# Target flags and block masks stored as bf16 in the first stage, GpSimd unrolled, coefficients loaded in 2000-byte pieces

### Which function is being tuned?

```python
h = relu(layernorm(x))
for r in 0..3 (edge type of 5):   # messages to dst, mean per relation, 32 columns each
    msg = (h @ Ws[r] + bs[r])[src] * (et5 == r);  agg = segment_sum(msg, dst) / max(deg_r, 1)
x1 = x + concat(agg)
h = relu(layernorm(x1))
for layer in (1, 2):              # relational layer, 16 relations, 8 bases
    W = einsum('rb,bio->rio', comp, v);  m = (h @ W)[src, et16] / count(et16, dst)
    h = h_dst_sum(m) + h @ root + bias
    h = leaky_relu(layernorm(h) * g + b, 0.1)
out = x1 + h
```

### Which lines change?

In P, DVE writes the flag "same target as the edge before" and the relation masks as bf16, and SyncE stores them in DRAM; in A they are loaded (broadcast over partitions) in place of target and type indices, and DVE's two comparisons per pass go away. GpSimd's loops are unrolled: its indirect DMAs read the index tiles directly, with no copies, and twelve groups of look-ups go ahead of A. The root weights, biases and norms are loaded from ScalarE's queue, only they are centred at the start, and the 8 bases of both layers are centred between A and B. The coefficients lie in DRAM as 16 rows of 12500, so a load brings eight pieces of 2000 bytes per partition where it was one run of 16000. The load of x1 in C is split in two.

```diff
-        coef_dram = dram("coef_dram", [NG * R1 * GE])
+        cont_dram = dram("cont_dram", [1, E], BF16)
+        mask_dram = dram("mask_dram", [BLK, E], BF16)
+        coef_dram = dram("coef_dram", [R1, E])
...
         def coefs_of(i, r0, n):
-            return coef_dram[bass.ds(i * (R1 * GE) + r0 * GE, n * GE)]
+            return coef_dram[r0:r0 + n, bass.ds(i * GE, GE)]
...
-            for l, (root, v) in enumerate(((root1, v1), (root2, v2))):
-                sp.dma_start(wt[:, l, 0, :], root).then_inc(ld_w, 16)
-                sp.dma_start(wt[:, l, 1:9, :], v.rearrange("b i o -> i b o")).then_inc(ld_w, 16)
-            for l, (b, g, be, comp) in enumerate(((bias1, g1, be1, comp1), (bias2, g2, be2, comp2))):
-                sp.dma_start(brow[:, l, :], b.partition_broadcast(128)).then_inc(ld_w, 16)
-                sp.dma_start(bcol[:, l:l + 1], b.unsqueeze(1)).then_inc(ld_w, 16)
-                sp.dma_start(ln[:, 2 * l:2 * l + 1], g.unsqueeze(1)).then_inc(ld_w, 16)
-                sp.dma_start(ln[:, 2 * l + 1:2 * l + 2], be.unsqueeze(1)).then_inc(ld_w, 16)
-                sp.wait_ge(dve_const, 1)
-                sp.dma_start(take[96:96 + R1, 2 + BLK + l * B1:2 + BLK + (l + 1) * B1], comp).then_inc(ld_w, 16)
...
+            sp.wait_ge(dve_const, 1)
+            for l, (v, comp) in enumerate(((v1, comp1), (v2, comp2))):
+                sp.dma_start(take[96:96 + R1, 2 + BLK + l * B1:2 + BLK + (l + 1) * B1], comp).then_inc(ld_take, 16)
+                sp.dma_start(wt[:, l, 1:9, :], v.rearrange("b i o -> i b o")).then_inc(ld_v, 16)
             sp.dma_start(node_row.rearrange("(p c) o -> p (c o)", p=P), no_row[:, :]).then_inc(tab_cleared, 16)
+            def store_runs(i, q):
+                done = st_first if type(i) is int and i < 2 else st_runs[q]
+                sp.dma_start(cont_dram[:, bass.ds(i * GE, GE)], contb[0:1, q, :]).then_inc(done, 16)
+                sp.dma_start(mask_dram[:, bass.ds(i * GE, GE)], hotb[64:64 + BLK, q, :]).then_inc(done, 16)
+            def load_edges(i, q):
+                sp.dma_start(grp(cont, i, GE), cont_dram[0, bass.ds(i * GE, GE)].partition_broadcast(128)
+                             ).then_inc(ld_e[q], 16)
+                for r in range(BLK):
+                    sp.dma_start(mask[r * HEAD:(r + 1) * HEAD, q, :],
+                                 mask_dram[r, bass.ds(i * GE, GE)].partition_broadcast(HEAD)).then_inc(ld_e[q], 16)
             def pass_p(i, k, q, four):
                 if not is_last(i):
                     sp.wait_ge(dve_const, 1)
                     reuse(sp, cnt_hot, i)
                     load_count(i + 1, 1 - q)
+                if type(i) is not int or i > 0:
+                    if is_last(i):
+                        sp.wait_ge(cnt_hot, i)
+                    store_runs(i - 1, 1 - q)
+                if type(i) is int and i == 3:
+                    sp.wait_ge(st_first, 64)
+                    load_edges(0, 0)
+                    load_edges(1, 1)
...
-            def load_edges(i, q):
-                sp.dma_start(dstb[:, q, :], dst_ext[bass.ds(i * GE, GE + 1)].partition_broadcast(128)).then_inc(ld_e[q], 16)
-                sp.dma_start(et5b[:, q, :], et5[bass.ds(i * GE, GE)].partition_broadcast(128)).then_inc(ld_e[q], 16)
...
-                    sp.wait_ge(cont_ready, i + 1)
+                    sp.wait_ge(msg_ready, i + 1)
                     load_edges(i + 2, q)
...
-            def next_indices(ap, i, q, n):
-                nc.gpsimd.tensor_copy(nowidx[:, q, 0:n], column(ap, i)).then_inc(now_ready, 1)
...
-            def save_found(i, k, q):
-                pool.wait_ge(looked[q], (k + 1) * 64)
-                nc.gpsimd.tensor_copy(found[:, bass.ds(i * TG, TG)], rowsrc[:, q, :]).then_inc(found_now, 1)
...
+            def every_group(body):
+                for i in range(NG):
+                    body(i, i // 2, i % 2)
...
+                        out=gat[:, q, j0 + j, :], out_offset=None, in_=tab,
+                        in_offset=bass.IndirectOffsetOnAxis(ap=idx[:, i, j:j + 1], axis=0),
+                    ).then_inc(done[q], 16)
...
+            for i in range(2):
+                gather_sources(i, 0, i)
+                gather_dests(i, 0, i)
+            every_group(store_rows)
+            for i in range(EARLY):
+                look_up(i)
...
+            def look_up(i):
+                pool.wait_ge(row_stored, 16 * NT)
+                for j in range(TG):
+                    pool.indirect_dma_start(
+                        out=found[:, i * TG + j:i * TG + j + 1], out_offset=None, in_=node_row,
+                        in_offset=bass.IndirectOffsetOnAxis(ap=gidx[:, i, j:j + 1], axis=0),
+                    ).then_inc(looked, 16)
...
+                    elif (kind, j) == ("L", 0) and i + EARLY < NG:
+                        look_up(i + EARLY)
...
-                reuse(pool, st_out[q], 16 * TG * k)
-                done = counted(pool, out_reg)
-                pool.wait_ge(slots_ready, 1)
-                nc.gpsimd.tensor_copy(nowout[:, q, :], column(tidx, i)[:, 0:TG]).then_inc(out_now, 1)
-                pool.wait_ge(slots_ready, 1)
-                pool.wait_ge(out_now, done)
-                pool.wait_ge(m_out, done)
+                pool.wait_ge(m_out, i + 1)
                 for j in range(TG):
                     pool.indirect_dma_start(
-                        out=out, out_offset=bass.IndirectOffsetOnAxis(ap=nowout[:, q, j:j + 1], axis=0),
+                        out=out, out_offset=bass.IndirectOffsetOnAxis(ap=tidx[:, i, j:j + 1], axis=0),
                         in_=x1b[:, q, j, :], in_offset=None, bounds_check=N - 1, oob_is_err=False,
                     ).then_inc(st_out[q], 16)
...
+            for l, (root, b, g, be) in enumerate(((root1, bias1, g1, be1), (root2, bias2, g2, be2))):
+                act.dma_start(wt[:, l, 0, :], root).then_inc(ld_w, 16)
+                act.dma_start(brow[:, l, :], b.partition_broadcast(128)).then_inc(ld_w, 16)
+                act.dma_start(bcol[:, l:l + 1], b.unsqueeze(1)).then_inc(ld_w, 16)
+                act.dma_start(ln[:, 2 * l:2 * l + 1], g.unsqueeze(1)).then_inc(ld_w, 16)
+                act.dma_start(ln[:, 2 * l + 1:2 * l + 2], be.unsqueeze(1)).then_inc(ld_w, 16)
...
-                act.dma_start(coefb[:, q, :, :].rearrange("p b e -> p (b e)"),
+                act.dma_start(coefb[:, q, :, :],
                               coefs_of(i, l * B1, B1).partition_broadcast(128)).then_inc(ld_coef[q], 16)
...
+            def center(b0_, n):
+                wv, ws = wt[:, :, b0_:b0_ + n, :], wsum[:, :, b0_:b0_ + n]
+                own_step(v.tensor_reduce(ws, wv, AX.X, ALU.add))
+                own_step(v.tensor_scalar(ws, ws, 1.0 / D, None, ALU.mult))
+                return v.tensor_tensor(wv, wv, ws.unsqueeze(3).to_broadcast([128, 2, n, 128]), ALU.subtract)
+            dve.wait_ge(ld_w, 16 * 15)
+            own_step(center(0, 1))
...
-                        reuse(dve, cnt_summed, i)
-                        v.tensor_tensor(contc[:, :], dstb[:, q, 1:GE + 1], dstb[:, q, 0:GE], ALU.is_equal)
-                        v.tensor_scalar(hotc[:, :], et5b[:, q, :], relno[:, :], None, ALU.is_equal).then_inc(cnt_hot, 1)
+                        if type(i) is not int or i > 3:
+                            dve.wait_ge(st_runs[q], (k - 1) * 32)
+                        elif i > 1:
+                            dve.wait_ge(st_first, 64)
+                        v.tensor_tensor(contb[:, q, :], dstb[:, q, 1:GE + 1], dstb[:, q, 0:GE], ALU.is_equal)
+                        v.tensor_scalar(hotb[:, q, :], et5b[:, q, :], relno[:, :], None, ALU.is_equal
+                                        ).then_inc(cnt_hot, 1)
...
-                elif j == 1:
-                    dve.wait_ge(ld_e[q], (k + 1) * 32)
-                    v.tensor_scalar(mask[:, :], et5b[:, q, :], blockno[:, :], None, ALU.is_equal)
-                    v.tensor_tensor(grp(cont, i, GE), dstb[:, q, 1:GE + 1], dstb[:, q, 0:GE], ALU.is_equal
-                                    ).then_inc(cont_ready, 1)
                 elif j == 2:
                     scale_and_shift(mv_s, s_sd, n, s_rs)
                 elif j == 7:
-                    dve.wait_ge(cont_ready, n)
+                    dve.wait_ge(ld_e[q], (k + 1) * (16 * (1 + BLK)))
                     dve.wait_ge(s_m0, n)
-                    v.scalar_tensor_tensor(msg[:, :], E2[:, 0:GE], b0t[:, 0:1], mask[:, :], ALU.add, ALU.mult
+                    v.scalar_tensor_tensor(msg[:, :], E2[:, 0:GE], b0t[:, 0:1], mask[:, q, :], ALU.add, ALU.mult
...
+            center(1, B1).then_inc(v_ready, 1)
```

More of the change, by code:

```diff
@@ L49 @@
 NX = 4
+EARLY = 12
 WIDE = 112
@@ L87, in gnn_kernel @@
         slotno = sb("slotno", [P, NT])
-        blockno = sb("blockno", [128, 1])
         epst = sb("epst", [128, 1])
         wt = sb("wt", [128, 2, 9, 128])
-        wsum = sb("wsum", [128, 18])
+        wsum = sb("wsum", [128, 2, 9])
         w0t = sb("w0t", [128, 4 * HEAD])
```

(119 more changed lines are left out.)

41 lines of the change are left out of this document (2 added, 39 removed).

### What does the profiler show before the change?

How to read it: one execution, slowest core, us unless ns; L and a number is a source line. 1 busy time by engine, 2 the same in 40 slices (tenths; PEclk the granted TensorE clock), 3 DMA queues, 4 the chain that set the end, 5 groups by cost and what they waited for, 6 DMA issues and landing times. The chain is left out here.

```text
span 1620.8 us, 26363 instructions
## 1 busy us (share of the span) xinstructions
PE 1217.5 (75%) x5882; PEld 854.3 (53%) x5882; DVE 1215.2 (75%) x3211; ACT 949.2 (59%) x3701; POOL 987.9 (61%) x888
## 2 busy tenths in 40 slices
PE   1777767577777777777774999999985778778775
PEld 0666656465666565665563566666652334334332
DVE  4778887688777778777773999999984656566563
ACT  1766676488888888888882766777751211211111
POOL 7654455676776666776624644445506777777774
PEclk9888788788887778877786999999997888888787
DMA  4254444455555565656635788888875566666561
GB/s 116 72 97 95 102 97 98 104 156 150 150 152 153 157 154 149 151 148 154 160 108 160 259 279 277 274 274 272 278 243 170 175 206 207 181 215 203 175 218 45
DMA packets 196359, 276.92 MB, mean 171 GB/s; under 512 B 52077, under 2 KB 157416, under 8 KB 189914
## 3 DMA queue, kind: packets, MB, share of 16 engines
q1 hardware_dynamic: 130234, 117.23, 27.1%
q10 hardware_dynamic: 19680, 126.98, 22.8%
q0 software_dynamic: 46400, 32.22, 9.8%
HBM read 198.40 MB, written 77.85 MB: 170 GB/s over the span
## 5 line engine op out<-in xcount | busy, mean ns | idle before, releaser
L1051 PE MATMUL bank<-scaled,wt 128*128 128x500 f32 x800 | 404.7, 627 | 16.3 <-DVE scaled L1376 16.3
L914 PE MATMUL bank<-ident,nd 125*128 125x125 f32 x1200 | 229.8, 327 | 179.2 <-DVE nd L1176 160.1
L663 POOL DMA_INDIRECT gat<-tab,nowidx x200 | 303.7, 1519 | 91.3 <-POOL nowidx L551 45.6
L1376 DVE TENSOR_TENSOR scaled<-fe,coefb 128x1000 f32<-128x1000 f32 x200 | 236.7, 1194 | 135.3 <-PE bank L1051 112.5
L545 POOL DMA_INDIRECT gat<-in_x,nowidx x200 | 253.7, 1269 | 132.4 <-DVE x1e L1337 79.8
L733 ACT ACTIVATE sq_d<-bank 125x128 bf16<-125x128 f32 x800 | 208.9, 275 | 143.0 <-PE bank L930 131.9
L914 PEld LDWEIGHTS bank<-ident,nd 125*128 125x128 f32 x1200 | 162.2, 166 | 240.6 <-DVE nd L1176 120.9
L1051 PEld LDWEIGHTS bank<-scaled,wt 128*128 128x128 f32 x800 | 148.6, 207 | 124.3 <-issue 76.0
L754 ACT ACTIVATE fd<-bank,ln 128x500 f32<-128x500 f32 x200 | 152.2, 761 | 58.3 <-PE bank L914 56.9
L733 ACT ACTIVATE sq_e<-bank 125x128 bf16<-125x128 f32 x300 | 77.4, 268 | 177.9 <-PE bank L919 173.6
L1181 DVE SCALAR_TENSOR_TENSOR zd<-fd 128x500 f32<-128x500 f32 x200 | 134.6, 673 | 55.3 <-ACT fd L754 55.3
(11 more groups left out here) (145 smaller groups left out, 2205.3 us busy)
## 6 DMA issues: line engine op xcount, KB each, us to landing
coefb<-coef_dram ACTq DMA_DIRECT2D x50, 2000.0 KB, 9.7
xin<-in_x ACTq DMA_DIRECT2D x96, 250.0 KB
out<-outr SPq DMA_DIRECT2D x100, 224.0 KB
own_dram<-fo SPq DMA_DIRECT2D x50, 250.0 KB, 9.0
own<-own_dram SPq DMA_DIRECT2D x50, 250.0 KB, 10.1
tab<-ne SPq DMA_DIRECT2D x50, 224.0 KB
tab<-ye SPq DMA_DIRECT2D x50, 224.0 KB
dstb<-in_dst_ext SPq DMA_DIRECT2D x25, 250.5 KB, 4.4
```

What stands on the lines that cost most here:

```text
L663: pool.indirect_dma_start(out=gat[:, q, j, :], out_offset=None, in_=tab, in_offset=bass.IndirectOffsetOnAxis(ap=nowidx[:, q, j:j + 1], axi ...
L914: t = nc.tensor.transpose(b[:, j * P:(j + 1) * P], rows[:, j, :], ident[0:P, 0:P])
L1051: nc.tensor.matmul(msg_bank[q][:, 0:GE], wt[:, l, 1 + b, :], scaled[:, b % NS, :], start=(b == 0), stop=(b == B1 - 1)).then_inc(m_mm, 1)
L1376: v.tensor_tensor(scaled[:, b % NS:b % NS + PAIR, :], fe[:, q, :].unsqueeze(1).to_broadcast([128, PAIR, GE]), coefb[:, q, b:b + PAIR, :], ...
```

### What were the times without the change?

| | us |
|---|---|
| measured, median of 3 | 1626.04 (1622.79 to 1627.17) |
| profiled execution | 1622.74, span 1620.8 |

### What happened to the run time?

Run time went down by 3.2%.

The changed kernel takes 1572.03 us (median of 4, 1570.59 to 1576.63) against 1625.58 us; the ratio is 0.9677, 95% interval 0.9653 to 0.9701. The profiled execution has a span of 1568.8 us where it was 1620.8, 52.0 us less. The forecast was 1556 us, so the kernel gained about 53 us where the sum of the forecast held 70.

The account below looks back on a forecast made before the run. The prediction took GpSimd to bound stage C, TensorE stage B, and ScalarE to be busiest in A. It summed 1626 - 50 (C) - 8 (start) - 12 (A) = 1556 us, 8 times in 10 between 1530 and 1592.

Parts of the forecast that it names:

- C is bounded by GpSimd, 2.1 us less per pass, 50 us in all: Stage C: GpSimd unrolled and without index copies takes 13.4 us per pass instead of 15.5, over 24 passes 50 us less.
- Nothing else of the change acts in C: Stage C: tacit; the forecast counted only GpSimd's unrolling and dropped copies there, 50 us, and no other part of the change.
- The start, 8 us: Start of the kernel: centring 2 blocks instead of 18 and lighter weight loads shorten DVE's work and waiting by 8 us.
- The centring of the 8 bases, moved between A and B, costs nothing: Between stages A and B: the moved centring lies beside the first gathers and adds 0 us.
- A, 0.5 us per pass for two comparisons less on DVE, 12 us: Stage A: two comparisons of about 0.6 us each leave DVE in 25 passes; 0.5 us per pass counted, 12 us.
- P keeps its length: Stage P: its time was claimed not to change, 0 us in the sum.
- B is bounded by TensorE and gains nothing; the smaller coefficient pieces raise the DMA share but stay under the limit: Stage B: TensorE, busy 99.51 of 100 us, keeps its time unchanged; DMA share rises from 0.81 to about 0.88.
- The way from A to B costs what it did: Between stages A and B: no gain or loss counted, 0 us in the sum.
- The way to slower, B bound by DMA and 1640 us: Rival: coefficient packets at 54 ns bind stage B by DMA, late gathers eat stage C's gain; about 1640 us; slower: 0.04.

### Why was the prediction right in its main step and expected too much in the sum?

The main cause of the measured 53 us is that GpSimd no longer loops and copies indices in stage C, which it bounded. With loop, copies and their waits put back on GpSimd in C alone, and all else of the change kept, C took 387.3 us (388.0 before, 344.8 after) and the kernel 1613.81 us: about 41 us of the 53 went with that one part. GpSimd's new program alone, put into the kernel before, gave 30 us (1596.42 us), so some 11 us of the 41 need the rest of the change beside it.

- **C is bounded by GpSimd, 2.1 us less per pass, 50 us in all.** Right in the mechanism, the term was a little large: 43.2 us were measured. The sum took a pass as eight issues and eight gaps, 13.4 us. Eight issues and gaps came to 13.0 us (229.1 + 51.4 us over 21.6 passes in 300 us), but 0.9 us per pass was a new wait of the scatters for DVE's sum of the group, so a pass took 13.9 us where it had taken 15.6. Once the bound is lifted, the next one is met part of the time. The 2.1 us had a slip of their own: the terms of the old pass, 11.05 + 4.0 + 0.6 us, add to 15.65 and not to the 15.5 that was used, and there are 25 passes and not 24; done so, the term is about 55 us and further off. The forecast treated loop and copies as one; copies and waits back in unrolled code gave C 364.2 us, so they are 19 us of the 43 and the looped code, with its registers and its longer waits for the copies, the other 23.
- **Nothing else of the change acts in C.** This step was tacit, and it is not quite so. GpSimd's new program alone, in the kernel before, brought C to 357.3 us. The other 12 us of C come only with the rest of the change. With the coefficients in runs of 16000 bytes again and all else of the change kept, C took 350.3 us, so the 2000-byte pieces are at most a part of it; the load of x1 in two parts is the other candidate, and it was not tried alone.
- **The start, 8 us.** Right: the first count was saved 9.2 us earlier. DVE waited 5.0 us for weights and not 12.4, and centring took 0.42 + 0.42 us where it took 2.55 + 2.56. No run changed the start alone.
- **The centring of the 8 bases, moved between A and B, costs nothing.** Right within the spread: with the pieces of before, the way from A to B took 60.7 us with the moved centring and 59.5 and 59.7 us in the two kernels without it.
- **A, 0.5 us per pass for two comparisons less on DVE, 12 us.** Right: 9.9 us, or 0.4 us per pass, of the 0.67 + 0.45 us that the two took in A. With the two comparisons put back A returned to 531.0 us (530.4 before) and the kernel to 1587.59 us, about 11 us more by the ratios (0.9742 against 0.9677). GpSimd's program has no part in it: alone, it left A at 531.4 us.
- **P keeps its length.** This step failed: P grew by 8.3 us and ate most of the light beginning. In its third pass DVE waited 9.9 us, because one semaphore counted the stores of the first two groups' flags and masks and the wait asked for both, though only the first one's tile was to be written; SyncE issued the second group's store of masks only at 59.3 us, behind the output tile that it had issued at 54.6 us. With a semaphore per group P took 242.8 us. The kernel then took 1568.78 us, about 7 us less by the ratios (0.9633 against 0.9677), though in the profiled executions the spans were 1568.2 and 1568.8 us, as B and C happened to be 8.8 us longer together. The prediction put P at nothing without a reason, and so left out the new stores and the order in which SyncE comes to issue them.
- **B is bounded by TensorE and gains nothing; the smaller coefficient pieces raise the DMA share but stay under the limit.** Half right. The share rose from 0.81 to 0.86 (0.88 was the estimate), yet B grew by 7.1 us: in all five kernels with the pieces B took 323.8 to 328.7 us, in the three without 316.7 to 320.7 us. With the runs of 16000 bytes put back in the changed kernel B took 320.7 us, so one pair gives the pieces 3 of the 7 us, less than the spread of 5, and the cause of the rest stays open. What goes with B's length is DVE's wait for x: 7.8 us after the change and 1.3 before, from 900 to 1170 us. The loads of x stand behind the coefficient loads in ScalarE's queue. Where the coefficients landed in 9.3 to 9.5 us, DVE waited 1.3 to 2.1 us for x; where they landed in 10.4 us (changed kernel, 16000-byte runs), 5.3 us; where they landed in 12.1 to 12.7 us (the five with the pieces), 7.8 to 11.9 us. A DMA share under 1 did not say that each transfer is in time. The Trainium skill (DMA: Bandwidth & Descriptors, Two DMAs through the same engine are not ordered) says that within one queue of one SDMA engine descriptors start in order. These waits fit that, but no run moved x to another queue, so it is not shown as their cause.
- **The way from A to B costs what it did.** Missed, in the kernel's favour, 4.9 us. TensorE's wait for the first gathered rows of B was 16.0 to 16.4 us in the three kernels with 16000-byte runs, the changed kernel with the runs put back among them, and 10.5 to 13.8 us in the five with the pieces (10.7 after the change). Two coefficient loads are issued beside those gathers. The Trainium skill (DMA: Bandwidth & Descriptors, Queues, rings and completion order) says that an engine switches between queues only at packet boundaries. These numbers fit that, if a gathered row then waits for less of the other queue; how the pieces help was not traced further. In the whole kernel the pieces neither gain nor lose: with the runs back it took 1578.30 us, ratio 0.9699 (0.9675 to 0.9723) against 0.9677 (0.9653 to 0.9701), not told apart.
- **The way to slower, B bound by DMA and 1640 us.** It didn't come. It priced each added coefficient packet at 54 ns, 150 us of all 16 engines. The queue of ScalarE took 48.6 us more of all 16 engines for the 44800 packets, about 17 ns each, so the DMA share of B stayed at 0.86 and B grew by 7.1 us.

The terms of the sum came to 50 + 12 + 8 = 70 us and measured 43.2 + 9.9 + 9.2 = 62.3 us; the stages that were put at zero added 8.3 + 7.1 - 4.9 = 10.5 us. The difference, 51.8 us, and 0.2 us less at the end are the span's 52.0. Of the 18 us that the sum had too much, 7.7 came from the sizes of its terms and 10.5 from the stages that it put at zero, where the unforeseen gain between A and B, by luck, hid part of two losses.

### What carries over to other kernels?

When an engine that issues indirect DMAs bounds a stage, index copies and loop registers between the issues are paid in full there, about 1.7 us in a pass of 15.6 here; in the stages that it did not bound the same new program gave nothing (A 531.4 us against 530.4, B 317.4 against 316.7). Give each buffer's store its own semaphore, and look at what the issuing engine does before it gets to that store. A change in the size of a transfer's pieces is to be looked at beside every other transfer that it shares a queue or an engine with: here it cut a wait for gathers by 5.7 us in one place and made the coefficient loads of the next stage land in 12.7 us and not in 10.4.

### What did the runs show of the hardware that was not expected?

The wait of GpSimd for its own copy was about 0.3 us before the gathers in unrolled code (6.3 us over 21) and 0.9 us in the loop (17.8 over 19), for a copy of 125 x 4 integers in both; before the scatters it was 0.8 us (17.2 over 21) in unrolled code too, and why is not known. As two issues have 0.3 us between them without any copy, the wait before the gathers is no longer than that gap. Gathers in C had a mean of 1462 ns in the looped kernel and 1442 ns with the loop back, 1350 to 1382 ns in the three unrolled ones shown here, though the quickest took the same 1.2 us in each; the cause was not looked for. A packet more in ScalarE's queue cost about 17 ns of one engine (48.6 us of 16 engines over 44800 packets) when runs of 16000 bytes were cut into pieces of 2000 with the same bytes in all. P was 3.6 us longer when GpSimd's program alone was changed (243.0 to 246.6 us), which no wait in the profile explains, and 242.8 us with the same program and a semaphore per group; so it is not shown that GpSimd's closer issuing costs P anything.
